# Routed expert pairs of an adaLN block: another order of the pair loop on three engines, and expert registers loaded up front

## The diff under test

Only order changes, and with it how far ahead each stage runs. In step n TensorE did: rows of n + 1, products turned of n - 1, gate and up of n, down of n - 1. It now does: gate and up of n, rows of n + 2, products turned of n - 1, down of n - 2. ScalarE and VectorE follow in the matching order. 48 registers hold the experts of 24 pairs; three loads of 16 registers fill them before the loop, and two more refill them in steps 10 and 18. Before, one load stood in front and four in the loop, ahead of steps 8, 16, 24 and 32. No buffer gets more slots.

```diff
 # ScalarE
             x_hi(0)
-            for n in range(NPAIR + 1):
-                if n + 1 < NPAIR:
-                    x_hi(n + 1)
-                if n > 0:
-                    g_rows_hi(n - 1)
+            for n in range(NPAIR + 2):
                 if n < NPAIR:
                     silu_rows(n)
-                if n > 0:
-                    y_rows(n - 1)
+                if n == 0:
+                    x_hi(1)
+                if n + 2 < NPAIR:
+                    x_hi(n + 2)
+                if 0 <= n - 1 < NPAIR:
+                    g_rows_hi(n - 1)
+                if 0 <= n - 2:
+                    y_rows(n - 2)
...
 # VectorE
             x_lo_rows(0)
             for n in range(NPAIR + 1):
-                if n + 1 < NPAIR:
-                    x_lo_rows(n + 1)
-                if n > 0:
-                    g_rows_lo(n - 1)
                 if n < NPAIR:
                     g_rows(n)
+                if n == 0:
+                    x_lo_rows(1)
+                if n + 2 < NPAIR:
+                    x_lo_rows(n + 2)
+                if 0 <= n - 1:
+                    g_rows_lo(n - 1)
...
 # TensorE
-            AHEAD = 8
-            expert = [[nc.alloc_register(PE_ENGINE, f"expert{a}_{n}") for n in range(2 * AHEAD)] for a in range(2)]
-
-            def load_experts(n):
-                if n % AHEAD == 0 and n < NPAIR:
-                    pe.load(expert[n // AHEAD % 2], places[0:1, 2 * NTL + 2 * n:2 * NTL + 2 * n + 2 * AHEAD])
+            HELD = 24
+            expert = [nc.alloc_register(PE_ENGINE, f"expert{n}") for n in range(2 * HELD)]
+
+            def load_experts(first, end, to):
+                pe.load(expert[2 * to:2 * (to + end - first)], places[0:1, 2 * NTL + 2 * first:2 * NTL + 2 * end])
...
             pe.wait_ge(s_places, 3)
-            load_experts(0)
+            for first in range(0, HELD, 8):
+                load_experts(first, first + 8, first)
             rows_back(0)
-            of = None
-            for n in range(NPAIR + 1):
-                if n + 1 < NPAIR:
-                    rows_back(n + 1)
-                if n > 0:
+            of = {}
+            for n in range(NPAIR + 2):
+                done_pairs = n - 2
+                if done_pairs > 0 and done_pairs % 8 == 0 and HELD + done_pairs <= NPAIR:
+                    load_experts(HELD + done_pairs - 8, HELD + done_pairs, done_pairs - 8)
+                if n < NPAIR:
+                    of[n] = experts_of(n)
+                    rows_gate_up(n, of[n])
+                if n == 0:
+                    rows_back(1)
+                if n + 2 < NPAIR:
+                    rows_back(n + 2)
+                if 0 <= n - 1 < NPAIR:
                     g_back(n - 1)
-                was = of
-                load_experts(n + 1)
-                if n < NPAIR:
-                    of = experts_of(n)
-                    rows_gate_up(n, of)
-                if n > 0:
-                    rows_down(n - 1, was)
+                if 0 <= n - 2:
+                    rows_down(n - 2, of[n - 2])
```

More of the change, by code:

```diff
@@ L1738, in _ @@
             down(UNITS_FIRST - 1)
-            AHEAD = 8
-            expert = [[nc.alloc_register(PE_ENGINE, f"expert{a}_{n}") for n in range(2 * AHEAD)] for a in range(2)]
-            def load_experts(n):
-                if n % AHEAD == 0 and n < NPAIR:
-                    pe.load(expert[n // AHEAD % 2], places[0:1, 2 * NTL + 2 * n:2 * NTL + 2 * n + 2 * AHEAD])
+            HELD = 24
+            expert = [nc.alloc_register(PE_ENGINE, f"expert{n}") for n in range(2 * HELD)]
+            def load_experts(first, end, to):
+                pe.load(expert[2 * to:2 * (to + end - first)], places[0:1, 2 * NTL + 2 * first:2 * NTL + 2 * end])
             def experts_of(n):
-                regs = expert[n // AHEAD % 2]
-                return [pe.snap(regs[2 * (n % AHEAD) + i], min_val=0, max_val=E - 1) for i in range(2)]
+                return [pe.snap(expert[2 * (n % HELD) + i], min_val=0, max_val=E - 1) for i in range(2)]
             def row(w, e, first, end):
```

## The program it belongs to

```python
probs = softmax(xt @ w_router)                      # T x 16
top_w, top_i = top_k(probs, 4)
top_w = top_w / sum(top_w)
cw = zeros(T, 16).at[arange(T)[:, None], top_i].add(top_w)
g = silu(einsum('td,edh->teh', xt, we1)) * einsum('td,edh->teh', xt, we3)
g = g * cw[:, :, None]
moe_out = einsum('teh,ehd->td', g, we2)
shared = silu(xt @ ws1) * (xt @ ws3) @ ws2
out = shared / 5 + moe_out * (4 / 5)
```

## The kernel as it stood

| what | value |
|---|---|
| median of 3 runs | 420.08 us (419.67 to 420.94) |
| the profiled execution: its own time, its span | 420.63 us, 418.9 us |
| TensorE matmul busy | 349.9 us, 84% of the span |
| VectorE, ScalarE, GpSimd busy | 274.2, 199.4, 237.0 us |
| routed loop, 240 to 360 us: TensorE busy in each 10 us | 8.56 to 9.97 us, granted clock 1.00 |
| the same: VectorE, ScalarE, GpSimd busy in each 10 us | about 5.1, 5.2, 5.7 us |
| the same: mean busy share of the DMA engines | 0.50 to 0.58 |

### Its profile

How to read it: one execution, slowest core, us unless ns; L and a number is a source line. 1 busy time by engine, 2 the same in 40 slices (tenths; PEclk the granted TensorE clock), 3 DMA queues, 4 the chain that set the end, 5 groups by cost and what they waited for, 6 DMA issues and landing times.

```text
span 418.9 us, 8372 instructions
## 1 busy us (share of the span) xinstructions
PE 349.9 (84%) x2372; PEld 317.5 (76%) x2372; DVE 274.2 (65%) x742; ACT 199.4 (48%) x437; POOL 237.0 (57%) x328
## 2 busy tenths in 40 slices
PE   4988999975999996797455998989989899899660
PEld 2687899975998995686455888888888889788660
DVE  1969988879797566157877454545545445438987
ACT  2546677642666546247342455545545545442110
POOL 1577996645788878877771165555555555620000
PEclk9969999968699999699596899999999999999896
DMA  7274300000001229962223455555555555259812
GB/s 246 69 244 123 102 14 26 14 13 3 14 31 59 85 87 315 354 230 102 111 99 105 114 166 155 153 158 147 171 144 158 171 153 143 77 188 413 328 52 75
DMA packets 54732, 56.65 MB, mean 135 GB/s; under 512 B 17440, under 2 KB 47008, under 8 KB 54688
## 3 DMA queue, kind: packets, MB, share of 16 engines
q1 hardware_dynamic: 46688, 34.34, 28.0%
q0 software_dynamic: 6912, 19.93, 12.7%
q10 hardware_dynamic: 1088, 1.84, 1.2%
HBM read 31.56 MB, written 24.53 MB: 134 GB/s over the span
## 4 chain that ended last, share of the span: by engine, by line
PE 43%; DVE 19%; POOL 15%; issue 14%; ACT 5%; DMA 2%; SPq 1%; DVEq 0%; ACTq 0%; POOLq 0%
PE ps L1438 13%; POOL xg_rows L566 13%; PE ps L1439 10%; PE ps L1440 10%; ACT xT_hi L822 2%; PE ps L1764 2%; DVE y_in L1223 2%; PE ps L1794 2%; DVE gT_lo L1380 2%; DVE y_in L1225 1%; DVE y_in L1233 1%; POOL hrow L551 1%; DVE xT_lo L1373 1%; PE ps L1445 1%; DVE x L1237 1%
## 5 line engine op out<-in xcount | busy, mean ns | idle before, releaser
L593 POOL DMA_INDIRECT y_rows<-y_sb,dest x80 | 76.9, 962 | 72.1 <-ACT y_sb L847 58.3
L1438 PE MATMUL ps<-rpool 128*128 128x256 f32 (+3 forms) x228 | 72.1, 316 | 6.8 <-DVE rpool L1256 4.5
L566 POOL DMA_INDIRECT xg_rows<-hrow,slot_u x64 | 66.5, 1039 | 19.0 <-issue 17.9
L1439 PE MATMUL ps<-rpool 128*128 128x256 f32 (+3 forms) x228 | 68.7, 301 | 0.0
L1440 PE MATMUL ps<-rpool 128*128 128x256 f32 (+3 forms) x228 | 68.7, 301 | 0.0
L1373 DVE TENSOR_TENSOR xT_lo<-ps,xT_hi 128x512 fp32r<-128x512 f32 x40 | 27.7, 692 | 41.6 <-ACT xT_hi L822 41.6
L1438 PEld LDWEIGHTS ps<-rpool 128*128 128x128 f32 x228 | 46.8, 205 | 9.0 <-DVE rpool L1256 4.7
L1438 PE MATMUL ps<-w_hi_routed,xT_hi 128*128 x160 | 49.6, 310 | 3.6 <-issue 3.6
L1439 PEld LDWEIGHTS ps<-rpool 128*128 128x128 f32 x228 | 46.8, 205 | 0.5
L1440 PEld LDWEIGHTS ps<-rpool 128*128 128x128 f32 x228 | 46.6, 204 | 0.6
L1439 PE MATMUL ps<-w_lo_routed,xT_hi 128*128 x160 | 45.9, 287 | 0.0
(11 more groups left out here) (218 smaller groups left out, 959.4 us busy)
## 6 DMA issues: line engine op xcount, KB each, us to landing
xs<-xg_rows SPq DMA_DIRECT2D x80, 128.0 KB
y_in<-y_rows SPq DMA_DIRECT2D x8, 1024.0 KB, 13.3
w_raw_routed<-in_L_ffn_we_dram SPq DMA_DIRECT2D x4, 768.0 KB, 9.3
xg_rows<-empty SPq DMA_DIRECT2D x1, 2304.0 KB, 8.2
x_in<-in_L_attn_x_dram SPq DMA_DIRECT2D x16, 128.0 KB, 2.2
out_dram<-x SPq DMA_DIRECT2D x16, 128.0 KB, 1.8
wmod_sb<-in_L_wmod_dram ACTq DMA_DIRECT2D x3, 512.0 KB, 7.4
w_raw_routed<-in_L_ffn_we_dram SPq DMA_DIRECT2D x1, 1536.0 KB, 14.1
```

The lines of the kernel that those rows point to most:

```text
L566: nc.gpsimd.indirect_dma_start(out=xg, out_offset=bass.IndirectOffsetOnAxis(ap=slot_u[:, t, k:k + 1].bitcast(U32), axis=0), in_=hrow[:, t, ...
L593: nc.gpsimd.indirect_dma_start(out=yb, out_offset=bass.IndirectOffsetOnAxis(ap=dest[:, r, i:i + 1].bitcast(U32), axis=0), in_=y_sb[:, r, i ...
L1438: nc.tensor.matmul(dst, w[0], x_[0], start=first, stop=False)
L1439: nc.tensor.matmul(dst, w[0], x_[1], start=False, stop=False)
```

## On the chip

Change in run time: -2.5%.

The changed kernel took 410.73 us as a median of 10 runs (407.20 to 414.68), the kernel before beside it 420.22 us (419.67 to 423.33). The ratio is 0.9752, with a 95% interval of 0.9719 to 0.9785: faster by 2.5%, about 10.4 us. Two of the ten runs after (414.13 and 414.68 us) fell in a slower state and are left out of the ratio, which is why it gives more than the 9.5 us between the two medians.

A forecast was written before the change was run, and what follows sets the result against it. A chain of waits through ScalarE and VectorE copies bounds the loop; removing it gains 14.4 us over 39 intervals, less about 2 us for loads, some 12 us, with loop start costs cancelling: 408 us, between 404 and 413.

The forecast's parts named there:

- one chain of waits in the loop: Loop over 40 routed pairs: ScalarE and VectorE copies of next rows, then products, precede the down product; 3.37 us a pair.
- every input of TensorE is ready about a pair earlier: Routed loop after the change: TensorE's inputs come about a pair earlier, so the loop is TensorE bound.
- the wait before the down product: Switch from last gate and up matmul to down product: 0.52 us instead of 0.12, so 0.40 us wait per pair.
- 3.0 us a pair, TensorE bound: Routed loop after the change: 2.90 us a pair plus about 0.1 us of filling, against 3.37 before.
- 0.1 us of filling at the switches: TensorE's switches in the loop: about 0.1 us of pipeline filling left per pair, raising 2.90 to 3.0 us.
- The start of the loop: Ahead of the loop: two further loads cost under 1 us; the first gate product starting before the second pair's rows returns it.
- about 12 us for the loop: Routed loop: 39 intervals gain 14.4 us, less about 2 us for the two loads that stay, leaving some 12 us.
- The two loads left in the loop: Register loads on TensorE, 0.9 us each: two stay in the loop and take about 2 us off the gain.
- the added loads in front: Before the loop: two further register loads fall mostly into the wait for the first rows, costing under 1 us.
- The way to the other side: Scatters start a pair later, ring still four: landings of some 5 us would give 3.5 us a pair, near 424 us; slower 0.04.
- a landing of 1.5 us: GpSimd's two scatters of 0.96 us per pair land about 1.5 us after the last one ends.
- landings of up to 2.6 us: VectorE in the loop: estimated to tolerate scatter landings of about 2.6 us.

## Review

### Why the prediction was right, and where its sizes were off

The forecast was 408 us, between 404 and 413; measured were 410.7 us. It saw one chain of waits in the loop and said that it goes when every input of TensorE is ready about a pair earlier. That mechanism held.

**The main cause** is the order of the pair loop. With the new order alone and the old register loads the kernel took 410.2 us against 420.6, as fast as with both (410.7). In the trace a pair went from 3.37 to 2.94 us, 16.6 us over 39 intervals. Before, TensorE waited about 0.40 us at the switch to each down product: while twelve gate and up matmuls ran, ScalarE and VectorE had to do the copies of the next pair's rows and then those of the turned products. After, that wait is gone. The rows' copies still go first; what changed is that a whole pair of TensorE's work now lies between the turning and the down product.

**One wait, or two.** The forecast took the wait before the down product for the only one. It was the longer of two chains. With the rows moved out of the way and their copies put last, but the products still turned ahead of the gate and up product and the down product one pair behind, an undisturbed pair stood at 3.18 us and the kernel at 416.2 us: there the gate and up product, silu, weighted product and its turning form a closed loop. Putting these products behind the next gate and up product, and the down product two pairs behind, opens that loop too. The forecast did not name the second chain, and it stayed right because the change opens both. That part is luck.

**3.0 us a pair, TensorE bound.** Expected was 3.30 - 0.40 = 2.90 us, plus 0.1 us of filling at the switches. An undisturbed pair took 2.81 us. The added 0.1 us was wrong in sign: with inputs ready, the next group starts 0.12 to 0.13 us behind the last matmul, hardly later than any matmul does. The new order even saves a little at a switch. Before, the gate product stood behind the turnings, and its second matmul started 0.20 us after its first; now it stands behind the down product, and all of its matmuls start 0.12 us apart. The start of the loop was held to cost nothing, and in the trace it cost 1.9 us, though the old order's own traces differ there by 2.6 us. For the average of all pairs, 2.94 us with loads and waits, the forecast of about 12 us for the loop was too low by 4 to 5 us in this trace.

**The registers.** The two loads left in the loop were charged 0.9 us each. With the registers alone the kernel gained 1.9 us; on top of the new order nothing is seen of them (ratios 0.9778 without, 0.9752 with them, with overlapping intervals). Already in the kernel before, the pairs behind a stall catch up part of it: 4.16, 3.18 and 3.22 us against three times 3.30, so it cost 0.66 us and not 0.9. The forecast that the wait for the first rows hides the added loads in front held: these rows were turned 0.2 us later (225.73 us against 225.53), and their transfer was issued 0.14 us later.

**The way to the other side.** The forecast named the scatter that starts a pair later while the ring stays at four, and held it for slack, from a landing of 1.5 us and an estimate that VectorE could wait for landings of up to 2.6 us before TensorE stands. That mechanism did act, in part. VectorE, which may write a pair's destinations only when the scatter of four pairs ago has landed, waited 46.6 us in all, where it had not waited before, and behind the longest of them TensorE waited 0.80 and 0.58 us. With eight slots instead of four for the destinations alone the kernel took 403.9 us, ratio 0.9611 against 0.9752. So this term, set to zero in the forecast, was worth about 6 us. It was mis-sized because 1.5 us was one landing, the last of the stage, and was taken for all. In the loop landings took 1.6 to 3.3 us and once 4.0, and the nine from 2.4 us up were each followed by a stretched pair; so the limit was a little below the estimated 2.6 us, and the landings were well above the assumed 1.5 us. Why some landings take twice as long as others isn't shown. Traffic alone doesn't explain it: one of 1.6 us stands in the stretch from 255 to 265 us, where the DMA engines were 63% busy. The section "Anatomy of one DMA — SWDGE (gpsimd) path" of the Trainium skill's page "DMA: Bandwidth & Descriptors" puts the fixed part of such a DMA, set-up and completion together, at about 2.0 us, most of it the receipt of the write. Counted from GpSimd's end, the 1.5 us of the quiet case and the 2.2 us in the middle of the loop's landings lie on either side of it, and the 4.0 us show that one fixed number does not cover a loop in which the DMA engines are mostly 60 to 70% busy.

Two of these errors offset, and that the number came out within 3 us is in part luck. An undisturbed pair took 2.81 us where 3.0 were forecast, 7.4 us less over 39 intervals, and the waits for scatters, which the forecast left out, cost about 6 us. The trace compared here is a short run of the changed kernel (406.6 us, the others 407 to 415 us). Why others took up to 8 us more isn't shown: no trace of a longer one was compared. The kernel with eight slots spread over only 3.6 us, which points to the scatters' landing but doesn't prove it. The clock is a second candidate, and no run separates the two: the mean granted clock was 0.924 in the run of 406.6 us and 0.906 and 0.913 in the two longest, and with eight slots 0.923 in the shortest and 0.907 in the longest.

### What to carry to other kernels

When a loop over several engines waits on a chain, look for the second longest chain before pricing its removal: taking one out gains only the distance to the next (0.12 us here, from 3.30 to 3.18 us a pair), and the rest comes only when both are opened, to 2.81 us. Deepening a pipeline lengthens the life of every buffer that is filled early and freed late; go through the rings and lengthen the cheap ones, as here two integers per row, worth some 6 us. The time that a DMA takes to land must be read in the loop itself and over many of them, not once at the quiet end of the stage: the slowest ones cost the time.

### What the runs showed of the hardware

A scatter of 128 rows of 1 KB (one of a pair's two) holds GpSimd for 0.96 us, and back to back they start 1.27 us apart. From GpSimd's end to the start of the instruction that waits for the landing it took about 1.5 us with no further scatters behind it, and in the loop 1.6 to 3.3 us over 33 waits, 2.2 in the middle, and once 4.0. A load of 16 registers from SBUF left TensorE without work for up to 0.9 us in the loop before; with the pairs behind it catching up, it cost 0.66 us. The matmuls of the routed loop, with 256 columns of expert weights addressed by registers, start 0.12 us apart at a granted clock of 1.00 (2.4 GHz). A switch between groups whose inputs are ready costs no more than that, 0.12 to 0.13 us, but the second matmul behind turnings starts 0.20 us after the first instead of 0.12.
